# One tile in eight of a product-key lookup computed by products with the whole table, with a new order of the steps

## The edit

Every fourth group, one of its two tiles is computed without gathers: of 43 tiles, 5. At the start the down half of the table is transposed on TensorE, in 32 pieces, and written to DRAM. For a dense tile, in two halves of the table, `d_x` multiplies all rows of the down table with the tile's tokens and ScalarE applies the gelu to the whole result; `d_spots` writes one-hot rows of the two index parts, `d_w` multiplies them into the matrix of weights of each token and expert, `d_weigh` multiplies this into the gelu; `d_o` multiplies with the up table. The table is read from DRAM for each dense tile through four buffers. Its pieces are put between the others over four steps, named D, E, F and G; a turn of these is run five times. To make room, the expert weights are no longer resident: two experts' weights are held and the next are loaded on ScalarE's queue, several buffers share memory, and in the main steps the experts have one bank and the dense tile the other. Some pieces of a step run inside the next, the first layer of one group in four is run a step ahead, and the experts' order against the other work is new. The loops are written out. Attention runs two steps behind the first layer's group, and there are three steps after the last gather where there were two. The order of step D on TensorE, cut, is in the diff as an example.

```diff
+TURNS = GROUPS // 4
+HALF = EXP // 2
+CH = 4
+NCH = HALF // CH
+ROUND = 8
...
-        w1_s = sb("w1_s", [D, E, HID])
-        w2_s = sb("w2_s", [D, E, HB, D])
+        w1_b = sb("w1_b", [D, 2, HID])
+        w2_b = sb("w2_b", [D, 2, HB, D])
...
+        gs = sb("gs", [128, HALF, 128])
+        tb = sb("tb", [128, 4, CH, D])
+        hot1 = sb("hot1", [128, 2, ROUND // 2, EXP])
+        hot2 = sb("hot2", [128, 2, ROUND // 2, 2, HALF])
+        pick = sb("pick", [128, 3, HEADS * TOPK])
+        cols = sb("cols", [128, 2, 64])
+        own = sb("own", [128, 2, 64])
+        qd = sb("qd", [D, 128])
+        wk = gs[:].rearrange("p i n -> p (i n)")[:, 0:(E - 2) * 2 * HID].rearrange("p (e h) -> p e h", e=E - 2)
+        turned = nc.dram_tensor("turned", [2 * NCH * D, CH * EXP], F32, kind="Internal").ap()
...
+        def turn_steps(step, R, more):
+            step(R, "D", (R * 4, NB), (R * 4 - 1, R * 4, NB))
+            step(R, "E", (R * 4 + 1, NB), (R * 4, R * 4 - 2, NB))
+            step(R, "F", (R * 4 + 2, NB), (R * 4 + 1, R * 4 + 1, NB))
+            step(R, "G", (R * 4 + 3, NB), (R * 4 + 2, R * 4 + 3, NB), more)
+        def all_steps(step):
+            step(0, "R", None, None)
+            step(0, "N", (0, REST), None)
+            step(0, "D", (1, NB), (0, 0, REST))
+            step(0, "E", None, (1, 1, NB))
+            step(0, "F", (2, NB), None)
+            step(0, "G", (3, NB), (2, 3, NB))
+            for R in range(1, TURNS - 1):
+                turn_steps(step, R, True)
+            turn_steps(step, TURNS - 1, False)
+            n = 4 * TURNS
+            step(TURNS, "1", (n, NB), (n - 1, n, NB))
+            step(TURNS, "2", (n + 1, NB), (n, n - 2, NB))
+            step(TURNS, "3", None, (n + 1, n + 1, NB))
+        Step = namedtuple("Step", "R k s att moe more here early late")
+        steps = {}
+        def note(R, k, att, moe, more=True):
+            steps[k, R] = Step(R, k, order(R, k), att, moe, more and k in "RNDEFG", units(R, k), second(R, k), following(R, k, more))
...
+            def up_rows(R, half, c):
+                i = half * HALF + c * CH
+                sp.dma_start(tb[:, c % 4, :, :], table.rearrange("(a b) w -> a b w", b=EXP)[:, i:i + CH, D:ROW]).then_inc(d_tab[c % 4], 16)
+            def down_rows(half, c):
+                i = half * NCH + c
+                sp.dma_start(tb[:, c % 4, :, :].rearrange("p a d -> p (a d)"), turned[i * D:i * D + D, :]).then_inc(d_tab[c % 4], 16)
+            def feed(R, half, lo, hi):
+                for c in range(lo, hi):
+                    if R < 0:
+                        continue
+                    sp.wait_ge(d_used, chunk(R, half, NCH + c) + 1)
+                    if c + 4 < NCH:
+                        up_rows(R, half, c + 4)
+                    elif not (half == 1 and R == TURNS - 1):
+                        down_rows(1 - half, c + 4 - NCH)
...
-            gather(0, 1, N, True)
-            with pool.Fori(1, GROUPS + 1) as g:
-                gather(g * 2 - 1, 0, 128, False)
-                gather(g * 2, 1, 128, False)
+            gather(0, 0, 2, N, True)
+            gather(1, 1, 0, 128, False)
+            gather(2, 2, 1, 128, False)
+            for R in range(TURNS):
+                gather(R * 7 + 3, R * 8 + 3, 2, 128, False)
+                gather(R * 7 + 4, R * 8 + 4, 0, 128, False)
+                gather(R * 7 + 5, R * 8 + 6, 1, 128, False)
+                gather(R * 7 + 6, R * 8 + 7, 0, 128, False)
+                gather(R * 7 + 7, R * 8 + 8, 1, 128, False)
+                gather(R * 7 + 8, R * 8 + 9, 0, 128, False)
+                gather(R * 7 + 9, R * 8 + 10, 1, 128, False)
...
+            def expert_pe(g, nb, i, both):
...
+                to = X[i % 2] if both else X[0]
+                kept = both and e > 1
+                wa = wk[:, e - 2, 0:HID] if kept else w1_b[:, e % 2, :]
+                wb = wk[:, e - 2, HID:2 * HID] if kept else w2_b[:, e % 2, :, :].rearrange("p m d -> p (m d)")
+                if not (first(g) and i < 1):
+                    pe.wait_ge(x_out, g * USES + i - (1 if both and 0 < i < USES - 1 and not (g == 4 * TURNS - 1 and i == 2) else 0))
...
+            def table_turns():
+                for c in range(2 * NCH):
+                    pe.wait_ge(rows_in[c % 8], c // 8 * 16 + 16)
+                    if c >= 2:
+                        pe.wait_ge(rows_out, c - 1)
+                    for q in range(CH):
+                        ins = pe.transpose(X[c % 2][:, q * EXP:q * EXP + EXP], gs[:, 4 * (c % 8) + q, :], ident[:])
+                    ins.then_inc(rows_ps, 1)
+                pe.wait_ge(rows_out, 2 * NCH)
...
+            def d_turn(R):
+                pe.wait_ge(d_pick, R + 1)
+                pe.wait_ge(d_act, R * 33 + NCH)
+                for odd in range(2):
+                    r = slice(odd * 64, odd * 64 + 64)
+                    for q in range(3):
+                        ins = mm(X[1][r, q * 64:q * 64 + 64], pick[:, q, :],
+                                 ident[:].rearrange("p (m o) -> p o m", o=2)[:, odd, :], start=True, stop=True)
+                ins.then_inc(d_ps, 1)
+            def d_x(R, half, lo, hi):
+                for c in range(lo, hi):
+                    if R < 0:
+                        continue
+                    if c == 0 and half == 0:
+                        pe.wait_ge(t_qrep, R * 8 + 5)
+                        if not first(R):
+                            pe.wait_ge(d_dve, R * 34)
+                    elif c == 0:
+                        pe.wait_ge(d_dve, R * 34 + 17)
                     else:
-                        pe.wait_ge(x_out, g * USES + (place["hidden", e, 1] + 1))
-                        for m in range(HB):
-                            ins = mm(X[i % 2][:, 0:n], w2_s[:, e, m, :], ht[:, e % 2, m, 0:n], start=(m == 0), stop=(m == HB - 1))
-                    ins.then_inc(x_ps, 1)
+                        pe.wait_ge(d_act, R * 33 + half * 17 + c)
+                    pe.wait_ge(d_tab[c % 4], loads(R, half, c))
+                    for q in range(CH):
+                        ins = mm(X[1][:, q * 128:q * 128 + 128], tb[:, c % 4, q, :], qd[:], start=True, stop=True)
+                    ins.then_inc(d_used, 1)
+            def d_w(R, half, lo, hi):
+                for r in range(lo, hi):
+                    if R < 0:
+                        continue
+                    pe.wait_ge(d_hot, R * 32 + half * 16 + r + 1)
+                    if r == 0:
+                        pe.wait_ge(d_act, R * 33 + 17 + half * 16)
+                    else:
+                        pe.wait_ge(d_dve, R * 34 + half * 17 + r)
+                    o = X[1][:, :].rearrange("p (i n) -> p n i", n=ROUND)
+                    for p in range(ROUND // 2):
+                        ins = mm(o[:, 2 * p:2 * p + 2, :], hot1[:, r % 2, p, :], hot2[:, r % 2, p, :, :], start=True, stop=True)
+                    ins.then_inc(d_ps, 1)
+            def d_o(R, half, lo, hi):
+                for c in range(lo, hi):
+                    if R < 0:
+                        continue
+                    if c == 0:
+                        pe.wait_ge(d_dve, R * 34 + half * 17 + 16)
+                    pe.wait_ge(d_tab[c % 4], loads(R, half, NCH + c))
+                    for q in range(CH):
+                        i = c * CH + q
+                        ins = mm(X[1][:, 0:D], gs[:, i, :], tb[:, c % 4, q, :], start=(i == 0), stop=(i == HALF - 1))
+                    ins.then_inc(d_used, 1)
 
 
...
+                d_o(R - 1, 1, 0, 4)
+                routed(before, route1)
+                early_turn(d)
+                d_o(R - 1, 1, 4, 5)
+                routed(before, route2)
+                d_o(R - 1, 1, 5, 8)
+                expert(d, 2)
+                d_o(R - 1, 1, 8, 9)
+                sums(before, 7)
+                expert(d, 3)
+                d_o(R - 1, 1, 9, 12)
+                expert(d, 4)
+                d_o(R - 1, 1, 12, 13)
+                gates_out(d)
+                d_o(R - 1, 1, 13, 16)
+                sums(before, 8)
+                d_x(R, 0, 0, 1)
+                expert(d, 5)
+                d_x(R, 0, 1, 2)
+                expert(d, 6)
+                d_x(R, 0, 2, 3)
+                expert(d, 7)
+                d_x(R, 0, 3, 4)
+                expert(d, 8)
+                turn_rows(d)
+                d_x(R, 0, 4, 5)
+                late_turn(d)
+                queries(d, 0)
+                queries(d, 1)
+                queries(d, 2)
+                sums(d, 2)
+                expert(d, 9)
+                d_x(R, 0, 5, 6)
+                keys(d, 0)
+                keys(d, 1)
+                expert(d, 10)
...
+            def d_gelu(R, half, lo, hi):
+                for c in range(lo, hi):
+                    if R < 0:
+                        continue
+                    act.wait_ge(d_used, chunk(R, half, c) + 1)
```

(193 more changed lines are left out.)

3499 lines of the change are left out of this document (3019 added, 480 removed).

## The computation

```python
h = tokens(x)                                   # 3 spliced frames -> 128
h = h + attn0(layernorm(h))                     # per sequence: Gram matrix and products
# product-key layer: 8 heads, 8 picks of 128 x 128 experts for each token
s, idx = top_k(sub_scores, 8)                   # two lists of 128 scores for each head
best_s, best_pos = top_k(s[:, :, 0, :, None] + s[:, :, 1, None, :], 8)
indices = take(idx[.., 0] * 128 + idx[.., 1], best_pos)
x = einsum('nd,nhkd->nhk', q_tok, w_down_embed[indices])
vals = gelu(x) * softmax(best_s)
h = h + einsum('nhk,nhkd->nd', vals, w_up_embed[indices])
h = h + causal_linear_attention(layernorm(h))   # 8 heads of 64
# mixture of 8 experts, 128 -> 512 -> 128, two gelus, gates from pooled tokens (top 2)
h = h + einsum('ebso,be->bso', eo, g)
```

## Baseline

| what | value |
|---|---|
| time, median of 3 (range) | 3653.28 us (3652.35 to 3660.28) |
| profiled execution, its own time | 3656.53 us |
| its span, instructions | 3654.8 us, 49852 |
| mean granted TensorE clock | 0.806 |
| busy TensorE (matmuls) | 2666.9 us (73%) |
| busy TensorE weight loads | 1675.7 us (46%) |
| busy VectorE | 2139.4 us (59%) |
| busy ScalarE | 1983.1 us (54%) |
| busy GpSimd | 2627.2 us (72%) |
| moved by DMA | 379.63 MB, mean 104 GB/s |

### Profiler output for the unedited kernel

The page is one execution under the profiler, slowest core; times in us unless marked ns, Lnnn a source line. Parts: engine busy times, 40 slices in busy tenths (PEclk is TensorE's granted clock), DMA queues, the critical chain, the costliest instruction groups (busy, mean ns, idle before and its releaser), DMA issues.

```text
span 3654.8 us, 49852 instructions
## 1 busy us (share of the span) xinstructions
PE 2666.9 (73%) x10631; PEld 1675.7 (46%) x10631; DVE 2139.4 (59%) x13273; ACT 1983.1 (54%) x5053; POOL 2627.2 (72%) x2772
## 2 busy tenths in 40 slices
PE   4455768777787877778787777778776777877588
PEld 2132535454454545445454544545444454544366
DVE  4345665565666555666656556665655666665542
ACT  1334555555556565555656555565655556565553
POOL 3777777777777777777777777777777777777740
PEclk7567778877878887888888878888878888888788
DMA  3233333333333334333433434333333333343320
GB/s 99 81 106 109 107 108 107 111 111 107 111 106 111 107 111 111 108 110 106 110 107 110 110 107 110 107 110 106 111 110 108 111 105 110 106 110 107 107 61 3
DMA packets 155456, 379.63 MB, mean 104 GB/s; under 512 B 50602, under 2 KB 66860, under 8 KB 154924
## 3 DMA queue, kind: packets, MB, share of 16 engines
q0 software_dynamic: 135168, 358.12, 34.7%
q1 hardware_dynamic: 20012, 19.10, 1.7%
HBM read 368.62 MB, written 2.79 MB: 102 GB/s over the span
## 4 chain that ended last, share of the span: by engine, by line
POOL 60%; issue 21%; PE 13%; DVE 3%; ACT 2%; DMA 1%; POOLq 0%; SPq 0%; DVEq 0%; ACTq 0%
POOL ring L456 60%; PE bank_u L533 2%; PE bank_x L679 2%; PE bank_x L675 1%; PE bank_s L524 1%; PE bank_l L609 1%; PE bank_l L617 1%; PE bank_l L605 1%; DVE ring L1214 1%; DMA ring<-in_table_dram,idx 1%; ACT ring L860 1%; PE bank_l L571 1%; ACT ht L921 1%; PE bank_l L584 0%; ACT vx L809 0%
## 5 line engine op out<-in xcount | busy, mean ns | idle before, releaser
L456 POOL DMA_INDIRECT ring<-in_table_dram,idx x2752 | 2624.7, 954 | 892.1 <-issue 889.0
L1214 DVE CUSTOM_DVE_ANT_0 ring<-ring,bank_q 128x128 f32<-128x128 f32 (+1 forms) x2752 | 587.0, 282 | 715.6 <-DMA ring<-in_table_dram,idx 647.7
L860 ACT ACTIVATE ring<-ring,vu 128x128 f32<-128x128 f32 (+1 forms) x2752 | 820.9, 389 | 83.2 <-DVE vu L1220 83.2
L533 PE MATMUL bank_u<-ring,ident 128*128 128x512 f32 (+1 forms) x1376 | 740.6, 688 | 107.9 <-ACT ring L860 107.9
L675 PE MATMUL bank_x<-z3t,w_s 128*128 128x255 f32 (+1 forms) x1408 | 435.6, 444 | 203.7 <-ACT ht L921 203.7
L921 ACT ACTIVATE ht<-bank_x,b_s 128x255 f32<-128x255 f32 (+1 forms) x704 | 289.5, 463 | 416.9 <-PE bank_x L675 415.2
L533 PEld LDWEIGHTS bank_u<-ring,ident 128*128 128x128 f32 (+1 forms) x1376 | 303.4, 226 | 447.6 <-issue 318.5
L675 PEld LDWEIGHTS bank_x<-z3t,w_s 128*128 128x128 f32 x1408 | 292.8, 220 | 309.2 <-ACT ht L921 227.0
L679 PE MATMUL bank_x<-ht,w_s 128*128 128x255 f32 (+1 forms) x1408 | 358.6, 400 | 21.9 <-ACT ht L921 21.9
L679 PEld LDWEIGHTS bank_x<-ht,w_s 128*128 128x128 f32 x1408 | 280.8, 205 | 78.2 <-ACT ht L921 37.1
L524 PE MATMUL bank_s<-ck,qt_s 128*128 128x512 f32 (+1 forms) x344 | 256.3, 838 | 13.4 <-ACT qt_s L809 13.4
(11 more groups left out here) (197 smaller groups left out, 3521.8 us busy)
## 6 DMA issues: line engine op xcount, KB each, us to landing
ring<-in_table_dram,idx POOLq DMA_INDIRECT x2752
w_s<-in_w_dram SPq DMA_DIRECT2D x2, 2048.0 KB
x_s<-in_xg_dram SPq DMA_DIRECT2D x21, 191.2 KB, 3.9
out_dram<-acc SPq DMA_DIRECT2D x21, 127.5 KB, 3.1
h1p<-h SPq DMA_DIRECT2D x43, 42.5 KB
h<-h2p SPq DMA_DIRECT2D x43, 42.5 KB
ring<-in_pq_w_dram SPq DMA_DIRECT2D x1, 512.0 KB, 3.7
ring<-in_pkeys_dram SPq DMA_DIRECT2D x1, 512.0 KB, 4.1
```

The costliest lines, as they stand in the source:

```text
L456: pool.indirect_dma_start(ring[0:rows, u, k, :], None, table, bass.IndirectOffsetOnAxis(ap=idx[0:rows, j, c:c + 1], axis=0)).then_inc(gath ...
L533: ins = mm(U[0:rows, :], ident[0:rows, 0:rows], ring[0:rows, u, 4 * c:4 * c + 4, D:ROW], start=(u == 0 and c == 0), stop=(u == UNITS - 1 a ...
L860: ins = act.activation(up, up, ACT.Copy, scale=vu[0:rows, u, k:k + 1])
L1214: ins = dve.tensor_tensor_reduce(w, w, qrep[r, j, :], 1.0, 0.0, ALU.mult, ALU.add, xu[r, k:k + 1])
```

## Measured

Change in run time: -3.7%.

| | before | after |
|---|---|---|
| time, median of 8 (range) | 3654.08 us (3650.53 to 3660.28) | 3521.67 us (3508.31 to 3531.12) |
| profiled execution, its own time | 3656.53 us | 3514.07 us |
| ratio to before, 95% interval | | 0.9634 (0.9617 to 0.9652) |

What follows compares the result with a forecast made beforehand. GpSimd's gathers set the pace before: 401 us less gives 3253, plus 65 for the tail and 25 at the start 3343. TensorE lengthening loop steps adds 135, so 3478; predicted 3475 us, between 3345 and 3630.

Steps and rivals of the forecast that it cites:

- 401 us for the gathers: GpSimd: 320 of 2752 gathers go, at 1.25 us each, 401 us less, to 3253 us.
- 25 us at the start: Before the first full steps: turning the table in 32 pieces, with transfers, adds 25 us, the rest hidden behind gathers.
- 65 us for a third step behind the last gather: Tail: three steps after the last gather where two took 134.8 us; adds 65 us.
- 147 us for a step of the loop: Loop: a step takes 147 us, 7 over its 112 gathers' 140, in 20 steps: +135 us.
- The reason given for those 147 us: TensorE in the loop: working in order, one bank each for experts and table, it won't be 97% busy.
- 135 us a step: TensorE's busy time in a loop step: 142 us at the old clock, perhaps 135 at a higher one.
- VectorE was forecast near 115 us a step: VectorE in the loop: 98 us a step before, an estimated 18 more for one-hot rows, near 115.
- ScalarE was forecast near 115 us a step: ScalarE in the loop: 94 us a step before, more table loads of 1.28 us, near 115.
- The way to the slower side: Loop: single expert bank leaves TensorE waiting for ScalarE in 24 uses; step 162 us, kernel 3780; slower overall 0.13.

## Looking back

### Why the kernel became 3.7% faster, and where the forecast was right and wrong

The change computes 5 of 43 tiles of the product-key layer without gathers. The main cause of the gain is the 320 gathers less: GpSimd starts one each 1.25 us and waited 3 us in all for anything else in the kernel before, so this is 400 us. That it is GpSimd's queue that held the old kernel was tested by itself: with 14 of every 16 gathers and all other work unchanged, the old kernel took 3354.6 us for 3653.9. That is 299 us for 344 gathers, where their pace would give 431. Of the 400 us, 258 were given back: 25 at the start, 160 in the loop, 72 in the tail.

Point by point:

- 401 us for the gathers, from the pace of 1.25 us: right, 400.0 in the trace.
- 25 us at the start, for turning the table: the size is right. The first gather of the loop's five turns, of four steps each, starts at 333.3 us where the same one started at 308.2, with two waits of 16 and 7 us for TensorE's sums ahead of it. The last piece of the table is turned at 103 us, ahead of both waits, and the order of the first steps is new as well; no run tells the two apart.
- 65 us for a third step behind the last gather: 72.3 measured, 207.8 us for 135.5. The reading, half of the two steps before, held.
- 147 us for a step of the loop, 7 over the gathers' pace: 148.6 measured (594 us for four, 562 before at 448 gathers). That is 160 us in all and not 135 (7 us in 20 steps are 140): some 117 us of waits, and 43 us of gathers that took longer themselves, 971 ns on the mean for 952. The loop is the term that was mis-sized, and with the tail it accounts for 32 of the 47 us by which 3521.7 us lies above the forecast of 3475; the traced execution was 8 us shorter than the median.
- The reason given for those 147 us was that TensorE, working in order, would be too full. Its busy time was forecast well (135 us a step, 131 measured, at a clock that rose from 0.82 to 0.93), and a dense product cost 0.295 us for 0.25. But fullness by itself is not what lengthens the loop. With three quarters of the dense products taken out and everything else left, the kernel took 3536.7 us, 0.4% more than the changed one by the ratios. The granted clock was then 0.85 in the loop for 0.92, the sums' matmuls took 688 ns for 648 and the experts' 453 for 421. So the run doesn't tell what the same products less would give at an unchanged clock. The page Trainium Kernel Development and Optimization of the Trainium skill says in its section Performance Expectations that matmul busy time is a bad metric for how close a kernel is to roofline (the most that the hardware could do), because matmuls are pipelined. No run here measures that distance.
- In its place: the dense tile lengthens the loop on several engines, VectorE most. With only a quarter of the one-hot work on VectorE the kernel was 66 us faster (53 by the medians alone, on two chips), with a copy in place of the dense gelu and so 176 table loads fewer 30 us, with a quarter of the dense products 14 us slower, and with all of these and a quarter of the table's transfers 111 us faster. The three alone add to 82; whether the rest is their working together, the transfers or the error of about 10 us in each was not tried.
- VectorE was forecast near 115 us a step, was at 112 of 148.6, and was dismissed for that. It costs GpSimd time in two ways. It makes the index lists that GpSimd waits for: ahead of a wait of 14 us, 13 dense pieces of 8.1 us stood between the instructions of one list, and GpSimd's waits for lists fell from 78 to 52 us with a quarter of the one-hot work. And 30 gathers took 1.5 us or more, most of them while VectorE multiplied one-hot rows; with a quarter of that work only 4 did, and all gathers together were busy 32 us less. A share of 75% over a turn tells neither.
- ScalarE was forecast near 115 us a step as well and was at 114. Its table loads doubled, 315 to 651, and cost it 431 us more. The forecast named them and was right that they would not set the pace by themselves. ScalarE: Activation LUTs of the Trainium skill, in What ACT_TABLE_LOAD costs, states 1283 ns for a load and about 1380 ns of drain with it, 2.66 us for a switch. The trace has the 1283 ns, and where activations stand on both sides the next one starts 1.31 us after the end of the one before the load; a drain doesn't show there. By that figure of the Trainium skill, 176 switches would be an estimated 468 us of ScalarE; 225 us of its busy time went and 30 us of the kernel's.
- The way to the slower side, TensorE waiting for ScalarE in each of the experts' 24 uses for want of a second bank, did not come. The idle time ahead of the experts' first products, for ScalarE, was 203.7 us in the kernel before:

```profile
L675 PE MATMUL bank_x<-z3t,w_s 128*128 128x255 f32 (+1 forms) x1408 | 435.6, 444 | 203.7 <-ACT ht L921 203.7
```

In the one after it is 108.9 us, for all releasers (99.3, and 9.6 for the 144 products whose weights lie in another buffer). The new order puts dense pieces between these uses; that this is what fills the time was not tried.

Three things stay open. With a quarter of the dense work a turn is still 573 us and not 562. The table's transfers were not cut by themselves; with a quarter of the products, those with the up table waited 19 us for them in 1200 us, where it had been 5.7. And the old order has a floor of its own: with 14 of 16 gathers its four steps took 588 us on the mean, and 593 to 595 in the middle of the loop, with no dense work at all; that is nearly the new order's 594 with it. How much of the gain is owed to the new order was not tried alone, since order and dense tile share buffers and banks. The tail was read from the trace alone; no run shortened it.

### What to carry to other kernels

Taking work off the engine that sets the pace is worth its time only down to the next floor, and that floor can be near though the other engines are at most 75% busy in the loop: find it by leaving out some of the pacing engine's work and nothing else, before building the replacement. Keep the replacement's pieces off the engine that the pacing engine depends on, and look whether the pacing instructions themselves grew longer: 184 us of VectorE's busy time were worth 66 us of the kernel's, 225 us of ScalarE's 30. Count the steps of a pipeline that run with no pacing work behind the loop; one more was 72 us here.

### What the runs showed of the hardware

- Less TensorE work did not mean a faster kernel: with a quarter of the dense products the granted clock of the loop was 0.85 for 0.92, and the same 128x512 sum took 688 ns an instruction for 648. In the kernel before, with TensorE busy 75% of such a stretch, the clock was 0.82; after, at 88%, 0.93.
- A gather mostly took 0.95 us and started 1.25 us after the last one, also while the mean traffic went from 104 to 148 GB/s. But 30 of 2368 behind the first tile took 1.5 us or more, up to 2.05 us, and in 23 of them VectorE started a 128x512 multiplication of two tensors in SBUF (the on-chip buffer). With the one-hot work cut to a quarter 4 gathers did, and in the kernel before none. That the multiplication holds the gather up is the reading that fits; the mechanism isn't shown.
- Activation table loads take 1283 ns and stand back to back with the activations around them; 176 of them less took 225 us from ScalarE's busy time and 30 us from the kernel's.
